# Taking out the TensorE products whose results nobody reads

**Profiler page.** How to read it: one execution, slowest core, us unless ns; L and a number is a source line. 1 busy time by engine, 2 the same in 40 slices (tenths; PEclk the granted TensorE clock), 3 DMA queues, 4 the chain that set the end, 5 groups by cost and what they waited for, 6 DMA issues and landing times.

```text
span 440.5 us, 15952 instructions
## 1 busy us (share of the span) xinstructions
PE 396.0 (90%) x7175; PEld 277.9 (63%) x7175; DVE 284.7 (65%) x884; ACT 163.3 (37%) x331; POOL 6.6 (1%) x13
## 2 busy tenths in 40 slices
PE   0999998776899999999899999999999998999992
PEld 0466978675777468875545668677665576666451
DVE  3376777855121596699777577659877447785543
ACT  2361141100253743344732703373124694325221
POOL 1000010000010000010000000000000000000000
PEclk9999999956599798999989989999999998999998
DMA  8884015000000060000024000000000000000000
GB/s 242 242 166 79 4 50 98 6 4 4 3 1 3 24 122 4 3 3 3 3 61 86 1 3 5 3 3 3 27 2 3 0 25 1 1 1 0 25 1 24
DMA packets 22107, 14.78 MB, mean 34 GB/s; under 512 B 6748, under 2 KB 20168, under 8 KB 21912
## 3 DMA queue, kind: packets, MB, share of 16 engines
q1 hardware_dynamic: 20968, 12.52, 12.6%
q10 hardware_dynamic: 1072, 1.25, 0.9%
HBM read 11.62 MB, written 2.15 MB: 31 GB/s over the span
## 4 chain that ended last, share of the span: by engine, by line
PE 70%; DVE 13%; ACT 10%; issue 5%; DMA 1%; ACTq 0%; DVEq 0%
PE PS L1387 53%; PE PS L1399 15%; ACT L439 3%; PE PS L1405 2%; DMA x_all<-L_attn_hidden_states 1%; ACT ffn L591 1%; DVE x_all L839 1%; ACT ysq L483 1%; DVE XV L947 1%; DVE sq L949 1%; DVE st L817 1%; DVE stat L976 1%; DVE ffn L1091 1%; DVE sq L950 1%; DVE rs L810 1%
## 5 line engine op out<-in xcount | busy, mean ns | idle before, releaser
L1387 PE MATMUL PS<-x2T,w 128*128 128x512 f32 x128 | 68.2, 630 | 1.1 <-ACT ffn L591 0.7
L1387 PE MATMUL PS<-xnT,wtap 128*128 128x512 f32 x96 | 49.6, 662 | 0.5 <-ACT xnT L452 0.5
L591 ACT ACTIVATE ffn<-PS 128x512 f32<-128x512 f32 x36 | 21.2, 592 | 58.4 <-PE PS L1387 46.0
L1387 PE MATMUL PS<-cst 128*128 128x128 f32 x282 | 41.3, 294 | 0.0
L1387 PE MATMUL PS<-toep,v 128*128 128x128 f32 (+2 forms) x288 | 39.5, 288 | 0.7 <-DVE S L961 0.7
L1387 PEld LDWEIGHTS PS<-cst 128*128 128x128 f32 x282 | 36.7, 202 | 5.0 <-issue 4.4
L1387 PEld LDWEIGHTS PS<-toep,v 128*128 128x128 f32 (+1 forms) x288 | 36.4, 198 | 3.2 <-issue 1.0
L1387 PEld LDWEIGHTS PS<-w,ffn 128*128 128x128 f32 x256 | 31.5, 193 | 7.6 <-DVE ffn L1091 4.1
L1387 PE MATMUL PS<-w,ffn 128*128 128x128 f32 x256 | 35.4, 284 | 0.4 <-DVE ffn L1091 0.4
L439 ACT ACT_TABLE_LOAD x24 | 30.8, 1283 | 8.2 <-issue 7.8
L1387 PEld LDWEIGHTS PS<-xnT,wtap 128*128 128x128 f32 x96 | 19.0, 208 | 22.2 <-issue 20.8
(11 more groups left out here) (192 smaller groups left out, 636.4 us busy)
## 6 DMA issues: line engine op xcount, KB each, us to landing
v<-v_phases SPq DMA_DIRECT2D x16, 288.0 KB, 5.4
x_all<-L_attn_hidden_states ACTq DMA_DIRECT2D x8, 128.0 KB, 7.3
toep<-fir_matrix SPq DMA_DIRECT2D x1, 1024.0 KB, 9.2
w<-L_ffn_W SPq DMA_DIRECT2D x4, 256.0 KB
v_phases<-vP SPq DMA_DIRECT2D x4, 256.0 KB, 2.6
out<-x_all SPq DMA_DIRECT2D x8, 128.0 KB, 2.1
toep<-fir_matrix SPq DMA_DIRECT2D x1, 512.0 KB, 9.9
w<-L_ffn_W SPq DMA_DIRECT2D x1, 512.0 KB
```

Source lines behind the costliest of these rows:

```text
L591: eng.activation(sg[:, n % 2, :], gate_bank(k, j), ACT.Silu).then_inc(s["sg_ready"], 1)
L1387: return T.matmul(o, lhsT, rhs, start=start, stop=stop)
```

**Old kernel.**

| what | value |
|---|---|
| time, median of 3 executions | 455.9 us |
| lowest to highest | 445.22 to 456.35 us |
| time of the profiled execution | 442.05 us |
| its span in the profile | 440.5 us |
| mean granted TensorE clock in it | 0.943 |

**Reference program.**

```python
q, k, v = (silu(conv4(ln(x) @ w)) for w in (w_q, w_k, w_v))   # 4 heads of 32
beta = sigmoid(ln(x) @ w_b)
# delta rule, chunks of 32 tokens: a triangular solve, then a scan over the chunks
M = eye + tril((k * beta) @ k.T, -1)
u, w = split(solve_triangular(M, [v * beta, k * beta]))
def step(S, q, k, u, w):
    u_adj = u - w @ S
    out = q @ S + tril(q @ k.T) @ u_adj
    return S + k.T @ u_adj, out
streams = [fir1(v), fir3(v), fir7(v), fir15(v), fir31(v), delta_out, v]
logits = gelu(concat(ln(x), mean_abs(streams)) @ gate_w1 + b1) @ gate_w2 + b2
o = rmsnorm(sum(streams * normalized(softplus(logits) + 0.02))) * norm_w
x = x + ln(o @ w_o)
y = ln(x)
h = u * silu(g)              # u, g = split(y @ W1[e]), for every expert e
x = x + ln(sum(cw[e] * h @ W2[e]) + shared(y))   # cw: the top two of softmax(y @ Wg.T)
```

**Change tried.** All 34 calls of `keep_warm` are taken out of TensorE's order, 141 products in all: 61 into bank 7 (tiles 0 to 2) and 80 into bank 1 (from tile 3's scan on). The helper stays, without a caller. The order of all other steps, on every engine, and all waits stay as they are. The first calls and the densest part, the rest is alike:

```diff
             x_transposes(0)
             turn_router()
-            keep_warm(7, 3)
             projection(0, 2, (0, 1))
...
             square_sums(0, 0)
-            keep_warm(7, 2)
             square_sums(0, 1)
-            keep_warm(7, 3)
             x_transposes(1)
-            keep_warm(7, 5)
             projection(1, 2, (0, 1))
...
             norms_across(0)
-            keep_warm(7, 2)
             norm_rows(0)
-            keep_warm(7, 9)
             grams(0, 0)
...
             expert_down(2, 1)
-            keep_warm(1, 3)
             expert_weights(2, 2)
-            keep_warm(1, 13)
             expert_gate(2, 3)
             expert_up(2, 3)
             expert_weights(2, 3)
             expert_down(2, 2)
-            keep_warm(1, 7)
             expert_gate(2, 4)
             expert_up(2, 4)
             expert_weights(2, 4)
             expert_down(2, 3)
-            keep_warm(1, 5)
             mixed_transposes(3)
```

More of the change, by code:

```diff
@@ L1721, in _ @@
             level(0, 8)
-            keep_warm(7, 5)
             norms_across(1)
-            keep_warm(7, 2)
             norm_rows(1)
             level(0, 9)
-            keep_warm(7, 6)
             grams(1, 0)
@@ L1823, in _ @@
             delta_tokens(1)
-            keep_warm(7, 4)
             fir(2, 0, 0, 2)
@@ L1959, in _ @@
             scan_state(3, 1)
-            keep_warm(1, 4)
             scan_solve(3, 1)
@@ L1964, in _ @@
             expert_up(1, 0)
-            keep_warm(1, 6)
             expert_gate(1, 1)
-            keep_warm(1, 3)
             expert_weights(1, 1)
-            keep_warm(1, 4)
             scan_state(3, 2)
@@ L1982, in _ @@
             expert_gate(1, 3)
-            keep_warm(1, 3)
             expert_weights(1, 3)
-            keep_warm(1, 2)
             scan_state(3, 4)
```

**Predicted.** The prediction took TensorE, busy for 90% of the span and carrying 70% of the chain that ended last, as the bound. From 455.9 us it subtracted 12 gained and added 13 lost to the clock: 457 us, range 440 to 476.

**Effect.** The edit cost 3.1% of the run time.

The changed kernel took 458.68 us, median of 4 executions (456.22 to 470.44); the kernel before took 450.56 us beside it (443.2 to 456.35, 4 executions). The ratio is 1.031, 95% interval 1.023 to 1.039: slower. Executions of one kernel differ by up to 5%, so the ratio leaves out those more than 1.5% above the fastest of their kernel, while the medians hold them all.

A forecast was written before the change was run, and what follows sets the result against it.

The forecast's parts named there:

- at most 41.3 us could be gained: TensorE: removing 141 unread products, 282 records, frees 41.3 us, the most the removal itself can give; only part on the path.
- The prediction took 12 us: Estimated gain on the path, out of the 41.3 us of TensorE time taken out.
- freed time turns into waiting for the other engines among the experts: 360 to 380 us: 10.5 us of own TensorE work stay; much freed time goes to waiting for VectorE and ScalarE.
- some 50 us more would be at half speed: Clock falls where filling is gone: 50 us more at half speed, costing 25 us of work where TensorE is the limit.
- The stretches named for it: 360 to 380 us, emptier without filling than stretches already at low clock, and 60 to 80 us, which loses work too.
- the exposure of the half-speed time: Half of the 25 us taken as exposed, since small products and waits fill the rest: 13 us lost.
- The predicted 457 us: Whole kernel: 455.9 - 12 + 13 = 457 us, range 440 to 476.
- Within 2%: Outcome that the whole kernel's time stays the same; chance 0.37.
- slower: Outcome that the changed kernel takes longer; chance 0.38. Its strongest case gave 475 us.

**Why the prediction was right about the clock and mis-sized its cost.**

The main cause: without the unread products TensorE's granted clock fell from 0.943 to 0.884 of full speed, 105 us at half speed in place of 50, and the work that is left took 30.2 us more of TensorE's time, more than the removal gave back (41.3 us less the 25.3 us that came back as waiting). This is shown by the run that kept all the products at their places but with 4 columns each: filling and idle time stayed as before (40.9 and 44.9 us), the clock fell to 0.871, and the span grew by the 29.0 us by which the other work was stretched. One stretch shows it directly: the same 54 records of filter products (two records for each product) take 6.91 us at a clock of 1.00 in the kernel before, 12.32 us at 0.52 in the changed one, 12.71 us at 0.50 with the 4-column products, and 6.91 us with only the products of tiles 0 to 2 kept.

- That at most 41.3 us could be gained, and only a part of it, held. Of the 41.3 us that went, 25.3 us came back as waiting, so 16.0 us were gained in the profiled execution; a straight line of span against time at half speed, fitted to 47 executions of the kernels before and after and of four variants, gives 10 us (standard error 2). The prediction took 12 us.
- That freed time turns into waiting for the other engines among the experts was seen rightly too. In TensorE's waits (waiter, releaser, us in total, times, longest) the changed kernel has 7.1 us on VectorE's multiply in the experts:

```profile
PE PS L1387 <- DVE ffn L1077: 7.1, 3, 3.8
```

  Before, the same line was 0.6 us. The longest, 3.8 us, stands where 13 unread products (26 records) ran for 4.80 us in the kernel before:

```profile
368.23 0.39 PE L1387 MATMUL PS<-cwT,selb 48*128 48x512 bf16 x1 [2.10 <-ACT ffn L591]
368.54 4.80 PE L1387 MATMUL PS<-cst 128*128 128x128 f32 x26
373.18 1.88 PE L1387 MATMUL PS<-x2T,w 128*128 128x512 f32 x4
```

  and in the changed kernel:

```profile
382.52 0.39 PE L1387 MATMUL PS<-cwT,selb 48*128 48x512 bf16 x1 [0.23 <-ACT ffn L591]
386.71 3.51 PE L1387 MATMUL PS<-x2T,w 128*128 128x512 f32 x4 [3.81 <-DVE ffn L1077]
```

  From the first line to the expert's products it is 4.19 us in place of 4.95, a gain of 0.8 us; then those products take 3.51 in place of 1.88 us, at a clock of 0.54 in place of 1.00, a loss of 1.6 us. The exchange of the whole change is in these lines. The 26 unread records had themselves run at a clock of 0.64: in the kernel before, time at half speed fell there on products that nobody reads.
- That some 50 us more would be at half speed held: 55 us. The stretches named for it fell, 360 to 380 us from 0.91 to 0.75 and 60 to 80 us from 1.00 to 0.91, but the one with the largest fall was not named: from 160 to 200 us, where the clock fell from 0.91 and 1.00 to 0.71 and 0.69 and 54 filter records took 12.32 in place of 6.91 us with no wait between them.
- The step that failed is the exposure of the half-speed time. The prediction priced 50 us at half speed at 25 us of work and let half of it, 13 us, reach the end, because small products and waits would fill the rest. Measured, TensorE's work was stretched by 30.2 us, and in the run with 4 columns the stretch reached the end whole, 29.0 of 29.0 us. By the line through the 47 executions a us at half speed costs 0.43 us: 55 x 0.43 = 24 us in place of 13. With the 10 us gained that is the 14 us by which the profiled spans differ, though these two executions are among those of the fit.
- The predicted 457 us lies beside the measured 458.68 us partly by luck: it started from the median of 455.9 us, and its sum added 1 us where 14 us were measured. That median of three held two executions at 456 us, while the kernel before took 440.0 to 443.7 us in the eight executions whose clock is known to be 0.939 or above. Against the two executions of 443.2 and 445.22 us beside it the change costs 3.1%, not the 0.2% of the sum. "Within 2%" and "slower" had been given nearly the same chance.

The Trainium skill, in "TensorE: Matmul & The Clock Gate", section "HAM oscillation — how this bites in real kernels", prices time at the lower clock at half of it. By that rule the 55 us more would cost an estimated 27.5 us; the trace comes near it for TensorE's own work (30.2 us more), and the executions come out a little below it in span, 0.43 us for each us.

Left open: how the time splits between the early and the late products is seen in one trace each and in two comparisons, one of which holds both a loss in proportion to the products and a loss that is mostly early. Most of it is early: 11.1 of the 14.2 us are lost by the transposes ahead of tile 0's experts (183.62 us before, 194.76 after). With the products of tiles 0 to 2 kept and the later ones taken out the kernel took 1.007 of the time before (interval 0.998 to 1.017). With the products taken out in tiles 0 to 2 alone the ratio was 1.012, interval 0.998 to 1.027. What a second helping costs rests on a few executions too: with twice as many products the span grew by 27.6 us at a clock of 0.959 and by 36.4 us at 0.934.

**What to carry to other kernels.**

A busy record of TensorE is not a fixed cost: before taking work off it, compare the granted clock of each stretch and of the engine's longest runs of back-to-back work, since here, on an engine that carries 70% of the chain, a us at half speed cost 0.43 us of the span, most of the half us that it takes from the work. Filling has to be measured by what it buys: the first 41 us bought more than they cost, the same engine time in products of 4 columns bought no clock (0.871, against 0.884 with no filling), and another 35 us cost 28 to 36. And compare several executions by span and clock, since the same kernel can move by nearly 5% by itself.

**What was not expected of the hardware.**

TensorE can be recorded busy for 90% of the span and be granted 0.871 of its clock, as with the 4-column products, where with 128 columns at the same 90% it was 0.943. Behind 26 filling records in a row with 128 columns the clock of an expert's products was 1.00, behind 26 with 4 columns 0.50, while in both cases the filling itself had run at 0.64. And one kernel, with the same instructions in the same order, was granted from 0.904 to 0.950 in different executions, with spans from 438.5 to 458.6 us.
